# The output stage of a two-layer graph network: row scales in PSUM, sums formed in place, whole-chunk ScalarE steps, one set of transpose banks

**Trace summary.** How to read it: one execution, slowest core, us unless ns; L and a number is a source line. 1 busy time by engine, 2 the same in 40 slices (tenths; PEclk the granted TensorE clock), 3 DMA queues, 4 the chain that set the end, 5 groups by cost and what they waited for, 6 DMA issues and landing times. The chain is left out here.

```text
span 2321.2 us, 42411 instructions
## 1 busy us (share of the span) xinstructions
PE 1801.5 (78%) x10394; PEld 1212.1 (52%) x10394; DVE 1715.9 (74%) x4154; ACT 1229.7 (53%) x2408; POOL 1549.9 (67%) x1237
## 2 busy tenths in 40 slices
PE   3764567877888887739999998978888887578887
PEld 2542334544554554526666666656666666215554
DVE  4546778888888888755656566557777777589998
ACT  1122223233333323227767676667777777459998
POOL 7556677888888888656777777745777777305443
PEclk9999999999999999999999999998999999789999
DMA  7947768787777777668778788766777777697985
GB/s 272 347 122 215 213 188 235 220 225 213 209 222 216 217 219 225 165 181 243 220 214 229 212 240 227 203 187 152 170 173 173 168 170 172 190 342 271 314 290 204
DMA packets 281055, 503.06 MB, mean 217 GB/s; under 512 B 95584, under 2 KB 96960, under 8 KB 280992
## 3 DMA queue, kind: packets, MB, share of 16 engines
q1 hardware_dynamic: 199456, 463.53, 60.3%
q0 software_dynamic: 81536, 38.81, 15.7%
HBM read 296.33 MB, written 205.83 MB: 216 GB/s over the span
## 5 line engine op out<-in xcount | busy, mean ns | idle before, releaser
L501 POOL DMA_INDIRECT gxw<-x,gidx x392 | 406.4, 1037 | 134.9 <-issue 108.4
L1105 POOL DMA_INDIRECT gxw<-agg_table,gidx x392 | 392.9, 1002 | 144.3 <-issue 123.3
L517 POOL DMA_INDIRECT agg_table<-gtot,sidx x196 | 325.8, 1662 | 133.1 <-issue 74.8
L1436 POOL DMA_INDIRECT nsum_table<-gtot,sidx x196 | 312.0, 1592 | 145.8 <-issue 51.8
L1847 POOL TENSOR_TENSOR big<-big,m 128x1024 f32<-128x1024 f32 x49 | 110.2, 2251 | 198.1 <-DMA out<-big 109.5
L816 PE MATMUL bank<-ident,gh 128*128 128x128 f32 x196 | 54.7, 435 | 186.2 <-DVE gh L616 186.2
L806 PE MATMUL bank<-gmsg,same 128*128 128x64 f32 x784 | 180.1, 425 | 0.5 <-DVE gmsg L569 0.5
L806 PEld LDWEIGHTS bank<-gmsg,same 128*128 128x128 f32 x784 | 170.9, 331 | 13.6 <-DVE gmsg L569 8.1
L959 PE MATMUL bank<-aux,w_upd1s 128*128 128x512 f32 x196 | 117.0, 682 | 62.9 <-DVE aux L1024 62.9
L816 PEld LDWEIGHTS bank<-ident,gh 128*128 128x128 f32 x196 | 35.1, 218 | 249.2 <-DVE gh L616 249.2
L829 PE MATMUL bank<-w_msg,ghid 128*128 128x64 f32 x392 | 96.5, 428 | 27.4 <-ACT ghid L741 27.4
(11 more groups left out here) (224 smaller groups left out, 5018.7 us busy)
## 6 DMA issues: line engine op xcount, KB each, us to landing
big<-nsum_table SPq DMA_DIRECT2D x64, 512.0 KB, 5.1
aux<-x SPq DMA_DIRECT2D x49, 520.0 KB, 4.6
agg_table<-big SPq DMA_DIRECT2D x49, 512.0 KB, 4.5
nsum_table<-big SPq DMA_DIRECT2D x49, 512.0 KB
centred_x<-big SPq DMA_DIRECT2D x49, 512.0 KB, 2.7
turned_h<-big SPq DMA_DIRECT2D x49, 512.0 KB, 3.8
aux<-agg_table SPq DMA_DIRECT2D x98, 256.0 KB
aux<-turned_h SPq DMA_DIRECT2D x196, 128.0 KB
```

The source lines that it names most:

```text
L501: pool.indirect_dma_start(gx[:, b, k, :], None, x, bass.IndirectOffsetOnAxis(index_of(b, k), 0)).then_inc(s_gx[b], 16)
L517: pool.indirect_dma_start(agg, bass.IndirectOffsetOnAxis(sidx[:, b, k:k + 1], 0), gtot[:, b, k, :], None, compute_op=ALU.add).then_inc(s_s ...
L1105: pool.indirect_dma_start(ga[:, b, k, :], None, agg, bass.IndirectOffsetOnAxis(index_of(b, k ^ 1), 0)).then_inc(s_ex[b], 16)
L1436: pool.indirect_dma_start(nsum, bass.IndirectOffsetOnAxis(psidx[:, slot, k:k + 1], 0), ptot[:, slot, k, :], None, compute_op=ALU.add).then ...
```

**Timings so far.**

| what | value |
|---|---|
| three runs | 2317.64, 2332.33, 2339.27 us |
| the profiled execution: its time, and its span | 2323.34 us, 2321.2 us |
| PE, DVE, ACT, POOL busy, whole span | 78%, 74%, 53%, 67% |
| mean granted TensorE clock | 0.96 |
| output stage in the trace | about 2080 to 2321 us |

**Computes.**

```python
h = maximum(_layernorm(x), 0.0)              # x: 100000 x 64, after the first layer
...
nbr_sumed = zeros((N_atoms, AF)).at[nbr_fea_idx[:, 0]].add(msg)
nbr_sumed = weighted_bn(nbr_sumed, weights, g2, b2)   # over all nodes, per feature
x = x + softplus(h + nbr_sumed)
```

**Modification.**

- The PSUM banks are allocated in pairs, so one instruction can read 1024 words. `affine`, Abs and the softplus take a whole chunk each.
- One pair holds the turned chunk (`pair[0]`), two hold `z` (`pair[1]`, `pair[2]`), and the fourth (`pair[3]`) holds the row scales, copied there by ScalarE ahead of the moments stage; `h` reads its scales from there.
- TensorE's order becomes `back(g + 1)`, `turn(g + 2)`; `turn(g)` waits for `affine(g - 1)`.
- GpSimd adds the row means into the buffer in which `c` was loaded (a ring of six), after `h` has read it and after the total of two chunks earlier. VectorE's total is written there as well and stored from there; the ring of output buffers goes.
- VectorE's order becomes total, `h`, softplus.
- The freed areas, and eight work tiles joined into one, keep 26 chunks of `nsum` instead of 20.

```diff
-        bank = [ctx.enter_context(nc.psum_tensor(f"bank{i}", [P, 512], F32)) for i in range(8)]
+        pair = [ctx.enter_context(nc.psum_tensor(f"bank{2 * i}", [P, 1024], F32)) for i in range(4)]
+        bank = [pair[i // 2][:, 512 * (i % 2):512 * (i % 2) + 512] for i in range(8)]
...
+        flat += [work[:, i * J * D:(i + 1) * J * D] for i in range(4)]
...
         def moments_scalar(act):
+            act.wait_ge(s_brs, 2 * HALVES)
+            nc.scalar.copy(rows_scale, r1[:, :]).then_inc(s_orow, 1)
...
+        CRING = 6
-        tb = [[bank[q] for q in range(2)], [bank[6 + q] for q in range(2)]]
-        zb = [[bank[2 + 2 * b + q] for q in range(2)] for b in range(2)]
+        zb = [1, 2]
+        rows_scale = pair[3][:, 0:CHUNKS * J]
...
         def output_gpsimd(pool):
             for g in range(CHUNKS):
-                pool.wait_ge(s_oc[g % RING], 16 * (g // RING + 1))
-                if g >= RING:
-                    pool.wait_ge(s_ost[g % RING], 16 * (g // RING))
+                pool.wait_ge(s_oh, g + 1)
+                if g > 1:
+                    pool.wait_ge(s_oo, g - 1)
                 at = chunk_of(g) * J
-                nc.gpsimd.tensor_tensor(ox1[g % RING], cin[g % RING], bcj(m1[:, at:at + J]), ALU.add).then_inc(s_ox1, 1)
+                nc.gpsimd.tensor_tensor(cin[g % CRING], cin[g % CRING], bcj(m1[:, at:at + J]), ALU.add).then_inc(s_ox1, 1)
...
-                nc.vector.scalar_tensor_tensor(out=oh[g % 2], in0=cin[g % RING], scalar=0.0, in1=bcj(r1[:, at:at + J]),
+                nc.vector.scalar_tensor_tensor(out=oh[g % 2], in0=cin[g % CRING], scalar=0.0,
+                                               in1=bcj(rows_scale[:, at:at + J]),
...
             for g in range(CHUNKS + 1):
                 if g > 0:
-                    softplus(g - 1)
                     total(g - 1)
                 if g + 2 <= LAST:
                     h(g + 2)
+                if g <= LAST:
+                    softplus(g)
...
-            affine(0, 0)
-            affine(0, 1)
+            affine(0)
             for g in range(CHUNKS):
                 if g < LAST:
-                    affine(g + 1, 0)
-                magnitude(g, 0)
-                magnitude(g, 1)
-                if g < LAST:
-                    affine(g + 1, 1)
+                    affine(g + 1)
+                act.wait_ge(s_oz, g + 1)
+                await_(act, s_olog, g)
+                nc.scalar.activation(chunk_of_words(oabs), pair[zb[g % 2]][:, :], ACT.Abs).then_inc(s_oabs, 1)
...
-            def turn(g, q):
+            def turn(g):
...
-                await_(pe, s_oaff, 2 * (g - 2) + q + 1)
-                for i in range(pairs):
-                    j = q * HJ + 2 * i
-                    ins = nc.tensor.transpose(tb[g % 2][q][:, P * i:P * i + P],
-                                              rows[:, j:j + 2, :].rearrange("p a d -> p (a d)"), ident[:, :])
+                await_(pe, s_oaff, g)
+                for q in range(2):
+                    for i in range(pairs):
+                        j = q * HJ + 2 * i
+                        ins = nc.tensor.transpose(bank[q][:, P * i:P * i + P],
+                                                  rows[:, j:j + 2, :].rearrange("p a d -> p (a d)"), ident[:, :])
                 ins.then_inc(s_oturn, 1)
 
-            def back(g, q):
-                pe.wait_ge(s_oaff, 2 * g + q + 1)
-                await_(pe, s_osp, 2 * (g - 2) + q + 1)
+            def back(g):
+                pe.wait_ge(s_oaff, g + 1)
+                await_(pe, s_osp, g - 1)
...
-            turn(0, 0)
-            turn(0, 1)
+            turn(0)
             for g in range(CHUNKS):
-                for q in range(2):
-                    back(g, q)
-                    if g < LAST:
-                        turn(g + 1, q)
+                if g == 0:
+                    back(0)
+                    turn(1)
+                if g < LAST:
+                    back(g + 1)
+                if g + 2 <= LAST:
+                    turn(g + 2)
```

More of the change, by code:

```diff
@@ L129, in build @@
         wsrc = sb("wsrc", [P, TILES])
-        gc = sb("gc", [P, 2 * GT, D])
-        gsq = sb("gsq", [P, 2 * GT, D])
-        gh = sb("gh", [P, 2 * GT, D])
+        work = sb("work", [P, 8 * GROUP])
+        of_work = lambda i: work[:, i * GROUP:i * GROUP + GROUP]
+        by_row = lambda ap: ap.rearrange("p (k d) -> p k d", d=D)
+        by_tile = lambda ap: ap.rearrange("p (b j d) -> p b j d", b=2, d=D)
+        gc = by_row(of_work(0))
+        gsq = by_row(of_work(1))
+        gh = by_row(of_work(2))
         gst = sb("gst", [P, 4, 2 * GT])
[L134 to L137, removed]
+        ght = of_work(3)
+        ghid = of_work(4)
+        gmsg = by_tile(of_work(5))
+        gtot = by_tile(of_work(6))
         ptot = gtot[:, :, :, :].rearrange("p b (h t) d -> p (b h) t d", t=2)
-        hid2 = sb("hid2", [P, GROUP])
+        hid2 = of_work(7)
         same = sb("same", [P, 2, 2 * GT, GROUP // 2])
@@ L1676, in build @@
         vsq = [area(12), area(13)]
[L1677 to L1680, removed]
+        vprod = [area(14)[:, 0:HJ, :], area(14)[:, HJ:J, :]]
+        vdiag = area(15)[:, 0:HJ, :]
+        vacc = area(15)[:, HJ:J, :]
+        flat = [big[:, i * J * D:(i + 1) * J * D] for i in range(16, 24)]
         flat += [aux[:, i * J * D:(i + 1) * J * D] for i in range(6)]
@@ L1741, in moments_vector @@
             dve.wait_ge(s_vtotals, 2)
-            link(nc.vector.tensor_scalar(mcol[:, 0:2], bank[6][:, 0:2], wsum_inv[:, 1:2], None, ALU.mult))
+            link(nc.vector.tensor_scalar(mcol[:, 0:2], bank[4][:, 2:4], wsum_inv[:, 1:2], None, ALU.mult))
             link(nc.vector.tensor_tensor(mcol[:, 5:6], mcol[:, 0:1], mcol[:, 0:1], ALU.mult))
@@ L1767, in moments_tensor @@
             for i in range(2):
-                ins = nc.tensor.matmul(bank[6][:, 0:2], fold[:, i, :, :].rearrange("p a d -> p (a d)"), msum[:, i:4:2],
+                ins = nc.tensor.matmul(bank[4][:, 2:4], fold[:, i, :, :].rearrange("p a d -> p (a d)"), msum[:, i:4:2],
                                        start=i == 0, stop=i == 1)
             ins.then_inc(s_vtotals, 1)
+        CRING = 6
         s_oc = [sem(f"s_oc{r}") for r in range(RING)]
+        s_orow = sem("s_orow")
         s_oturn = sem("s_oturn")
@@ L1785, in build @@
         s_ost = [sem(f"s_ost{r}") for r in range(RING)]
[L1786 to L1792, removed]
+        cin = [area(4 + r) for r in range(CRING)]
+        oh = [area(10), area(11)]
+        aff = area(12)
+        oabs = area(13)
+        ol = [area(14), area(15)]
         half = lambda ap, q: ap[:, q * HJ:q * HJ + HJ, :]
-        tb = [[bank[q] for q in range(2)], [bank[6 + q] for q in range(2)]]
-        zb = [[bank[2 + 2 * b + q] for q in range(2)] for b in range(2)]
+        chunk_of_words = lambda ap: ap.rearrange("p j d -> p (j d)")
+        zb = [1, 2]
+        rows_scale = pair[3][:, 0:CHUNKS * J]
         pairs = HJ // 2
@@ L1809, in load_c @@
                 if g >= RING:
-                    sp.wait_ge(s_ox1, g - RING + 1)
-                    sp.wait_ge(s_oh, g - RING + 1)
-                sp.dma_start(cin[g % RING], chunk_rows(ctab, chunk_of(g))).then_inc(s_oc[g % RING], 16)
+                    sp.wait_ge(s_oc[g % RING], 16 * (g // RING))
+                if g >= CRING:
+                    sp.wait_ge(s_ost[(g - CRING) % RING], 16 * ((g - CRING) // RING + 1))
+                sp.dma_start(cin[g % CRING], chunk_rows(ctab, chunk_of(g))).then_inc(s_oc[g % RING], 16)
             def load_n(v):
@@ L1819, in store @@
             def store(g):
+                if g >= RING:
+                    sp.wait_ge(s_ost[g % RING], 16 * (g // RING))
                 sp.wait_ge(s_oo, g + 1)
-                sp.dma_start(chunk_rows(out, chunk_of(g)), ox1[g % RING]).then_inc(s_ost[g % RING], 16)
+                sp.dma_start(chunk_rows(out, chunk_of(g)), cin[g % CRING]).then_inc(s_ost[g % RING], 16)
             for g in range(RING):
@@ L1827, in output_sync @@
                 load_n(v)
[L1828 to L1834, removed]
-                    store(g - 1)
+            for g in range(RING, CRING):
+                load_c(g)
+            for g in range(CHUNKS + 1):
+                if g > 0:
+                    store(g - 1)
+                if g <= LAST and not kept(g):
+                    sp.wait_ge(s_oturn, g + 1)
+                    load_n(chunk_of(g) + RING)
+                if g > 1 and g - 2 + CRING <= LAST:
+                    load_c(g - 2 + CRING)
             for r in range(RING):
@@ L1840, in output_gpsimd @@
             pool.wait_ge(s_bc1, 2 * HALVES)
-            pool.wait_ge(s_vcols, 1)
             for g in range(CHUNKS):
-                pool.wait_ge(s_oc[g % RING], 16 * (g // RING + 1))
-                if g >= RING:
-                    pool.wait_ge(s_ost[g % RING], 16 * (g // RING))
+                pool.wait_ge(s_oh, g + 1)
+                if g > 1:
+                    pool.wait_ge(s_oo, g - 1)
```

(80 more changed lines are left out.)

**After the run.** The kernel now needs 1.1% more time.

| | before | after |
|---|---|---|
| median of eight runs | 2327.27 us | 2352.51 us |
| profiled execution, its span | 2321.2 us | 2357.7 us |
| output stage, from the write of the last coefficient to the end | 2086.7 to 2321.2: 234.5 us | 2103.8 to 2357.7: 253.9 us |
| one chunk: first to last total, divided by 48 | 219.3 / 48 = 4.57 us | 237.4 / 48 = 4.95 us |

The kernel became slower: 1.0108 times the time before, with a 95% interval of 1.0078 to 1.0137, or 25 us in the medians. In the profiled executions the output stage took 19.4 us more; the other 17.1 us between their spans lie ahead of it, and the account of the forecast comes back to them. First to last total takes 18.1 of the 19.4 us.

What follows compares the result with a forecast made beforehand. The prediction took a closed chain of affine, back and turn as the bound: 1.32 + 0.3 + 3.7 us, 5.3 us a chunk, 34 us more over 49 chunks, perhaps 5 us given back; 2360 us, range 2330 to 2387 us.

Steps and rivals of the forecast that it cites:

- closes a chain: Output stage: back(g+2) waits for the whole affine(g+2), that for the whole turn(g+2); 5.3 us a chunk, 0.7 us more than before.
- The relief: Output stage, ScalarE and VectorE: one whole affine or Abs replaces two, h falls; taken alone, about 4.2 us a chunk.
- the scales out of SBUF and GpSimd's add moved away from the total: VectorE's h in the output stage: should fall from 1.70 us towards 1.2 us for these reasons.
- The sum: Output stage: affine, step to TensorE, back and turn give 5.3 us a chunk, 34 us more over 49 chunks.
- The step from ScalarE to TensorE: Term of the output-stage chain, from affine to TensorE: 0.3 us a chunk.
- The whole affine: Chain term on ScalarE: 0.79 us for a half plus about 0.53 us for another 512 words, 1.32 us.
- Back and turn: Chain term on TensorE: 1.93 us for a half; two halves back to back 3.5 to 3.9 us, say 3.7.
- fewer reloads and a smoother start: Gain set against the chain's 34 us: may give back 5 us.

**Why the forecast of a slower kernel was right, and what was off in its size.**

**Main cause.** The forecast said that TensorE's order back(g+1), turn(g+2), back(g+2), together with an affine that takes a whole chunk, closes a chain in which nothing on TensorE overlaps affine. That is what the runs show. TensorE can't start the next back before affine has ended, ScalarE can't start affine before the whole turn has ended, and the turn stands behind the whole of the back before it. In the kernel after the chain of waits holds only affine, 1.21 us, back and turn, 3.70 us, and the steps between, 4.98 us a chunk. From the first to the last total, start-up included, the chunk went from 4.57 to 4.95 us. Over the 48 steps that is 18.1 of the 19.4 us by which the output stage grew, from 234.5 to 253.9 us; the other 1.3 us lie between the last coefficient and the first total. Putting turn ahead of back on TensorE, and nothing else, brought the chunk to 4.17 us and the kernel to 2311.26 us, 41 us less. Taking turn, affine and back whole in the kernel before, on one set of turned banks, and nothing else of the change, brought 4.99 us a chunk and 2354.26 us.

**Whole chunks and their order, not the bank count.** One set of banks alone, with work by halves, kept 4.63 us a chunk and a ratio of 1.0023 (0.9986 to 1.0061). By halves, the affine of one half runs while the other half is on TensorE, and a turn of a half always stands behind a back that has waited for the same affine already. It is the whole-chunk step that leaves nothing to overlap in that order. Whole chunks with two sets weren't run; by the order of the instructions a second set couldn't help there, since turn already stands behind a back that has waited for the same affine. With the order turned round a single set is enough even for whole chunks.

**The relief was forecast rightly and was worth nothing where the change put it.** The forecast said that `h` would fall from 1.70 towards 1.2 us and that ScalarE alone would allow 4.2 us a chunk. `h` fell to 1.21 us and the total from 1.60 to 1.22 us, and with the chain open ScalarE ran at 4.20 us a chunk, busy 187.1 of 190 us. In the kernel after the gain turned into idle time: VectorE waited 70.1 us ahead of the softplus for Ln, and ScalarE 37.2 us ahead of affine.

**Why `h` fell.** The forecast gave two reasons, the scales out of SBUF and GpSimd's add moved away from the total. With the scales read from SBUF again, in the kernel with the order turned round, `h` stayed at 1.22 us and the time at 2312.78 us. So the placing of the add behind the total is enough, and the scales in PSUM aren't needed for the time. Whether they would have been enough with the add at its old place wasn't run. The kernel before shows the conflict (start us, us, engine, line):

```profile
2201.45 1.94 POOL L1847 TENSOR_TENSOR big<-big,m 128x1024 f32<-128x1024 f32 x1 [0.90 <-DMA out<-big]
...
2201.55 2.92 DVE L1855 SCALAR_TENSOR_TENSOR big<-big,r 128x1024 f32<-128x1024 f32 x1
```

The Trainium skill, "SBUF — State Buffer", section "Who interferes with whom", says that a VectorE instruction with two SBUF inputs contends with a GpSimd instruction that reads SBUF, and that the order in which they are issued decides which of them is blocked. The traces agree: with the scales in SBUF and the chain open, `h` started 0.23 us ahead, and took 1.22 us and the add 2.75 us instead of 1.90; in the kernel before, where the add had started 0.10 us ahead, `h` took 2.92 us.

**The size.** The sum gave 5.3 us a chunk and 34 us for the stage; it measured 4.98 us in the steady part and 19.4 us. Two terms were too large. The step from ScalarE to TensorE was put at 0.3 us, read from a place where TensorE also waited for the softplus; it measured 0.04 us, and 0.02 us back from TensorE to ScalarE, which the sum had left out. The whole affine was put at 1.32 us, with 0.53 us for its second 512 words at Exp's rate, taken as its time over its words; it measured 1.20 us, so the second half cost 1.203 - 0.776 = 0.43 us. Back and turn, put at 3.7 us, measured 3.70. The Trainium skill, "ScalarE: Activation LUTs", section "Step-by-step: what each stage is for", gives 0.833 ns an element, measured alike for all functions tried, once the pipe is full. The trace agrees: 0.427 us over 512 words is 0.834 ns each; dividing a whole instruction's time by its words counts its fixed part as rate.

The 5 us that fewer reloads and a smoother start were to give back aren't seen: from the last coefficient to the first total it took 10.9 us before and 12.2 us after, and the moments stage, from its first Square to the last coefficient, 83.1 us before and 83.0 us after. All the rest of the change, six more kept chunks included, is worth little while the chain is closed: with turn, affine and back whole alone the stage took 256.9 us, with all of the change 253.9 us. Nor were the transfers a limit of the kernel after: with TensorE's order turned round the same bytes went in 4.17 us a chunk.

That the total came out so close, 1.2% forecast and 1.1% measured, is partly luck. The sum was 14.6 us too large for the stage, and the medians moved by some 6 us more than the stage did. The interval, 0.8 to 1.4%, doesn't settle on which side of 1% the change lies.

**What stays open.** The medians differ by 25 us and the output stages by 19.4 us; the interval of the ratio, 18 to 32 us, contains 19.4 us alone. The profiled executions differ by 36.5 us, and 17.1 of these lie ahead of the stage: the last coefficient was written at 2086.7 us in the one and at 2103.8 us in the other. In the six profiled kernels it was written anywhere between these two, 2086.7 to 2097.4 us in the three built from the kernel before and 2094.5 to 2103.8 in the three built from the kernel after. The profiled execution of the kernel after was the slowest of its eight. An estimate that doesn't hang on one execution takes the stage, and the 2 us between time and span, off each kernel's median: the output stage then starts at 2091 to 2099 us in the six, at 2091 or 2094 us before by the two medians, 2327.27 and 2330.99 us, and at 2097 us after. So up to 6 us may come from the stages ahead, where the change moves tiles and adds one copy on ScalarE, or from scatter. Neither was shown.

**What to carry to other kernels.**

Before merging half-size steps into whole ones, write down for each pair of engines what each waits for, in the order of its instructions. If tile g+1 can't start on A before B has ended, and B waits for all of A's last piece, the period is the sum of both and not the larger of them. Here the cure cost nothing: issue first the piece that the other engine waits for (turn), and then the work that is wanted later (back). When all engines idle and a stage still grows, look for two engines that wait for each other. Relief on full engines counts only once that loop is shorter than they are.

**What the runs showed of the hardware that wasn't expected.**

- A step from one engine to the other over a semaphore costs little: in the kernel after 0.04 to 0.06 us from the end of affine to the first transpose, 0.02 to 0.04 us from the last transpose to affine (the ends of matmuls are modelled in the profile).
- ScalarE overlapped the end of one instruction with the start of the next where the next didn't read its result: with the chain open Abs started 0.10 us before affine had ended and affine 0.09 us before Ln had ended, while Exp and Ln, which read what the one before wrote, started 0.04 and 0.02 us after its end. Affine, Abs, Exp and Ln last 1.19, 1.01, 1.07 and 1.06 us, 4.33 us in sum, yet with the chain open one chunk takes 4.20 us from affine to affine.
- A tensor that lies in SBUF needn't leave it to avoid the conflict between VectorE and GpSimd; a start of `h` 0.23 us ahead was enough, at the cost of 0.85 us on GpSimd (2.75 against 1.90 us).
